# A two-layer graph kernel: another order of work in the passage from layer 0 to layer 1

**Profiler page.** The page is one execution under the profiler, slowest core; times in us unless marked ns, Lnnn a source line. Parts: engine busy times, 40 slices in busy tenths (PEclk is TensorE's granted clock), DMA queues, the critical chain, the costliest instruction groups (busy, mean ns, idle before and its releaser), DMA issues. The chain is left out here.

```text
span 1390.5 us, 42619 instructions
## 1 busy us (share of the span) xinstructions
PE 1233.6 (89%) x16661; PEld 1206.7 (87%) x16661; DVE 1134.7 (82%) x2361; ACT 863.3 (62%) x1518; POOL 207.4 (15%) x237
## 2 busy tenths in 40 slices
PE   0777878798998989898988798999999999999997
PEld 0777777798898989888888787999999999999997
DVE  6889888898998999888989667888778877677764
ACT  5522212554355445534543787999999999998891
POOL 3102332022022102201210213111111110000000
PEclk9999999999999999999999899999999999999999
DMA  9899999899999999999998103111111110000000
GB/s 317 343 414 413 415 413 419 340 364 385 372 363 385 393 388 359 409 361 373 365 376 333 31 1 101 40 38 38 38 38 38 39 39 17 17 17 17 9 1 10
DMA packets 78111, 306.87 MB, mean 221 GB/s; under 512 B 31376, under 2 KB 37584, under 8 KB 45264
## 3 DMA queue, kind: packets, MB, share of 16 engines
q1 hardware_dynamic: 53584, 287.73, 53.0%
q10 hardware_dynamic: 24448, 18.05, 4.3%
HBM read 290.64 MB, written 15.11 MB: 220 GB/s over the span
## 5 line engine op out<-in xcount | busy, mean ns | idle before, releaser
L374 PE MATMUL psum<-gparts,arena 128*128 128x195 bf16 x6784 | 588.3, 249 | 17.0 <-DVE arena L358 14.5
L374 PEld LDWEIGHTS psum<-gparts,arena 128*128 128x128 fp8e4 x6784 | 585.8, 98 | 19.1 <-issue 17.8
L323 ACT ACTIVATE arena<-arena,d_col 128x512 int8<-128x512 f32 x848 | 524.4, 710 | 43.7 <-DVE arena L355 41.8
L679 PE MATMUL psum<-arena 128*128 128x192 bf16 x4096 | 395.9, 260 | 7.9 <-DVE arena L471 6.1
L679 PEld LDWEIGHTS psum<-arena 128*128 128x128 fp8e4 x4096 | 367.7, 104 | 13.8 <-issue 9.3
L458 DVE TENSOR_SCALAR arena<-arena 128x2048 fp8e4<-128x2048 int32 x246 | 307.0, 1277 | 46.4 <-DMA arena<-adj 41.9
L823 ACT ACTIVATE arena<-psum 128x512 uint16<-128x512 f32 x128 | 76.3, 596 | 329.7 <-PE psum L662 329.7
L662 PEld LDWEIGHTS psum<-pack,arena 128*128 128x128 fp8e4 x4096 | 116.3, 96 | 127.4 <-issue 126.9
L662 PE MATMUL psum<-pack,arena 128*128 128x16 bf16 x4096 | 121.6, 169 | 114.4 <-DVE arena L458 101.5
L331 DVE TENSOR_SCALAR arena<-words 128x512 uint16<-128x512 uint16 (+1 forms) x424 | 102.5, 314 | 90.5 <-PE psum L374 86.0
L355 DVE TENSOR_TENSOR arena<-arena 128x2048 uint16<-128x2048 uint16 x106 | 129.9, 1226 | 28.5 <-ACT arena L323 24.2
(11 more groups left out here) (110 smaller groups left out, 678.5 us busy)
## 6 DMA issues: line engine op xcount, KB each, us to landing
arena<-adj SPq DMA_DIRECT2D x256, 1024.0 KB, 8.3
partial_sums<-gparts ACTq DMA_DIRECT2D x22, 390.0 KB, 7.8
arena<-partial_sums SPq DMA_DIRECT2D x11, 780.0 KB, 4.3
arena<-s_row SPq DMA_DIRECT2D x16, 256.0 KB, 3.3
pair_s<-s_row ACTq DMA_DIRECT2D x11, 256.0 KB, 9.1
arena<-x ACTq DMA_DIRECT2D x16, 128.0 KB, 7.4
x_rows<-arena ACTq DMA_DIRECT2D x16, 128.0 KB, 6.7
wh_rows<-arena ACTq DMA_DIRECT2D x16, 128.0 KB, 14.4
```

Of the source, the lines that this page charges most:

```text
L323: last = nc.scalar.activation(sign[:, h % 2, k, :], s_rows[:, par, :], ACT.Sign, bias=d_col[:, t:t + 1])
L374: last = nc.tensor.matmul(psum[:, 4 * par + b, g * 3 * DE:(g + 1) * 3 * DE], m[:, slot, (h % 2) * HC + k, b * P:(b + 1) * P].bitcast(FP8), ...
L679: last = nc.tensor.matmul(psum[:, bank, 0:3 * D], m8[:, t, :], h_parts[:, tt, :, :].rearrange("p c d -> p (c d)"), start=False, stop=(tt = ...
```

**Timings so far.**

| what | value |
|---|---|
| time, median of 3 runs | 1392.84 us |
| profiled execution: own time / span | 1392.38 us / 1390.5 us |
| TensorE busy (matmul) | 1233.6 us, 89% of the span |
| VectorE busy | 1134.7 us, 82% |
| ScalarE busy | 863.3 us, 62% |
| GpSimd busy | 207.4 us, 15% |
| mean granted TensorE clock | 0.962 |
| last multiply of layer 0 ends | 774.0 us |
| TensorE busy in 770 to 780 / 780 to 790 us | 4.13 of 10 / 8.21 of 10 us, granted clock 0.82 / 0.67 |
| first block's last VectorE instruction ends | 835.18 us |

**Reference program.**

```python
h = relu(layernorm(x))
x = x + ((adj == 1) @ h + h)              # layer 0
h = relu(layernorm(x))                    # layer 1
wh = h @ weight_w
e = leaky_relu((wh @ a_src)[:, None] + (wh @ a_dst)[None, :], 0.01)
attention = softmax(where(adj > 0, e, -1e9), axis=1)
x = x + attention @ wh + bias
```

**Patch.** VectorE spreads chunk 1 of superblock 0 and splits its half 2 inside the last turn's last step, not after it; splits of halves 5 and 7 each move up by one place. TensorE does halves 2 and 3 before `turn_h`, and one half between each two of the small products; half 7 comes before the mean, behind a wait for `g_built`. ScalarE takes the signs of half 3 in the last turn's last step; `take_exps` and `copy_s` of the last superblock but one move from the last turn to behind the last superblock's `root`.

```diff
@@ VectorE, body of a turn
                             if r == SPLIT_AT[n]:
                                 split_pair(sup, j)
+                        if last_turn(turn) and r == 7:
+                            edges_of(dve, 0, 0, 1, 1)
+                            split(dve, 0, 0, 2, 1)
@@ VectorE, after the turns
                 turns(dve, body)
                 add_parts(TURNS - 1, NB - 1)
                 add_x(NS - 1)
-                edges_of(dve, 0, 0, 1, 1)
-                split(dve, 0, 0, 2, 1)
                 centre(NS - 1)
                 split(dve, 0, 0, 3, 1)
                 scale(NS - 1)
                 edges_of(dve, 0, 0, 2, 1)
                 split(dve, 0, 0, 4, 1)
+                split(dve, 0, 0, 5, 1)
                 take_wh(NS - 1)
...
                 dve.sem_inc(d_abs_ready, 1)
-                split(dve, 0, 0, 5, 1)
                 edges_of(dve, 0, 0, 3, 1)
                 split(dve, 0, 0, 6, 1)
+                split(dve, 0, 0, 7, 1)
                 dve.wait_ge(g_built, done(NS))
...
                 dve.sem_inc(mean_sum_ready, 1)
-                split(dve, 0, 0, 7, 1)
                 edges_of(dve, 1, 1, 1, 1)
@@ TensorE, after the turns
-                multiply1(pe, 0, 0, 2, 1)
+                for h in range(2, 4):
+                    multiply1(pe, 0, 0, h, 1)
                 turn_h(NS - 1)
-                multiply1(pe, 0, 0, 3, 1)
+                multiply1(pe, 0, 0, 4, 1)
                 project(NS - 1)
-                multiply1(pe, 0, 0, 4, 1)
+                multiply1(pe, 0, 0, 5, 1)
                 turn_s(NS - 1)
-                for h in range(5, 7):
-                    multiply1(pe, 0, 0, h, 1)
-
+                multiply1(pe, 0, 0, 6, 1)
+                pe.wait_ge(g_built, done(NS))
+                multiply1(pe, 0, 0, 7, 1)
                 pe.wait_ge(s_copied, done(NS))
                 pe.wait_ge(mean_sum_ready, 1)
...
-                multiply1(pe, 0, 0, 7, 1)
                 pe.wait_ge(mean_taken, 1)
@@ ScalarE, body of a turn
                         if last_turn(turn) and r == 6:
                             signs(act, 0, 0, 2, 1)
+                        if last_turn(turn) and r == 7:
+                            signs(act, 0, 0, 3, 1)
...
-                        elif r == 6:
+                        elif r == 6 and not last_turn(turn):
                             take_exps(sup)
-                        elif r == 7:
+                        elif r == 7 and not last_turn(turn):
                             copy_s(sup)
@@ ScalarE, after the turns
                 store_x1(NS - 1)
-                signs(act, 0, 0, 3, 1)
                 root(NS - 1)
+                copy_s(NS - 2)
                 signs(act, 0, 0, 4, 1)
+                take_exps(NS - 2)
                 copy_turned(NS - 1)
-                signs(act, 0, 0, 5, 1)
+                for h in range(5, 7):
+                    signs(act, 0, 0, h, 1)
                 take_exps(NS - 1)
+                signs(act, 0, 0, 7, 1)
                 copy_s(NS - 1)
-                for h in range(6, NH):
-                    signs(act, 0, 0, h, 1)
                 for h in range(2, 6):
                     signs(act, 1, 1, h, 1)
```

**Estimate beforehand.** ScalarE was taken to set the first block's end: 16.6 us outside the signs, less 7.2 that stay (5.3 small work and DMA issues, 1.9 waits), saves about 9.4 us off the total. Predicted 1383.7 us, range 1379.5 to 1388.5.

**After the run.** Faster: a run takes 0.56% less time than it did.

The changed kernel took 1379.42 us, median of 8 runs (1377.62 to 1382.01); the kernel before took 1388.56 us in 8 runs (1379.23 to 1393.34). The ratio is 0.9944 with a 95% interval of 0.9923 to 0.9965: faster by 0.56%, or between 4.9 and 10.7 us (0.35% to 0.77%). The profiled execution took 1378.94 us, its span is 1377.1 us.

A forecast was written before the change was run, and what follows sets the result against it.

The forecast's parts named there:

- straight off the total: Passage and hand-over to the second block: all savings reach the total, as the matrix engine then runs 516.23 us without gap.
- The sum: ScalarE between 771.44 and its last signs: of 16.6 us outside the signs, 7.2 stay, about 9.4 us won.
- Two table loads of 1.28 us fall away: ScalarE's small work: square root follows square root, second exponential follows exponential, so two loads of 1.28 us go.
- The early split: VectorE ahead of the last reduce: first new chunk's spread and split fit into idle time; centring starts some 6 us sooner.
- every small product is ready before ScalarE asks for it: ScalarE's small steps after the turns: inputs are ready before it asks; 1.9 us of waits stay.
- one way to no gain: Second block: GpSimd's first add hangs on its own reduce, about 1392 us; within 0.5% was given 0.20.
- The slower way: Projected rows behind one more split: TensorE at lower clock delays exponentials some 6 us, about 1400 us; slower by over 0.5%: 0.04.
- Half 7: TensorE's half 7: gated by the last block of layer 1's operands by about 1 us, with slack.
- A rival that was tested: TensorE's clock: Follow-up theory, passage: gain comes from TensorE not pausing 7.66 us and running half 2 slowly; kept at work, 54 us or less.

The follow-up runs named there:

- the small work put back: Changed kernel with the last superblock but one's exponentials and copy of s put back into the last turn; passage 54.39 us, against 51.86 in the changed kernel.

**Why the prediction was right, and where it was not.**

**The main cause.** I call "passage" the stretch from the end of layer 0's last product to the end of the first block's last split on VectorE. Its end is set by ScalarE: nine groups of signs of about 5 us, and what stands between them (a group is one half of a chunk: superblock 0's halves 3 to 7 and superblock 1's halves 2 to 5). The passage became shorter by 9.30 us, from 61.16 to 51.86 us, because ScalarE stands still and loads tables less. Of the 9.3 us, 4.12 are a shorter wait for the turned s, a row that TensorE transposes and ScalarE copies (4.66 before, 0.54 after), 2.56 are two table loads and 1.70 the wait for the variance. The largest piece comes from the order of the signs: two more groups now stand ahead of ScalarE's last two small steps, one ahead of the exponentials and one ahead of the copy of s, where it waited 4.66 us. With that piece alone undone in the changed kernel 8.10 of the 9.30 us were lost; put alone into the kernel before it gained 4.23 us.

**What reached the end.** The prediction took every microsecond saved here straight off the total, because TensorE then runs some 516 us without a gap. TensorE's long run does start 29.62 us after the passage where it was 29.29 us, so 8.97 us reached it. But the run took 517.43 us in the trace after and 516.23 us in the one before, and from the start of the passage to the end of the span the two traces are 7.56 us apart. Over eight traces the run scatters from 516.10 to 517.43 us; no run shows that the change lengthens it.

**The sum was right.** The prediction said that of ScalarE's 16.6 us outside the signs 7.2 would stay, 5.3 of small work and 1.9 of waits, and 9.4 us be won. From the end of the signs before these nine groups (765.59) to the end of its last signs (817.45) it now takes 51.86 us; less the same 44.5 us of nine groups that is 7.3 us, with waits of 1.52 and 0.54 us for other engines' small products in it.

**Two table loads of 1.28 us fall away: right.** With the earlier superblock's exponentials and copy put back into the last turn, both loads came back and the passage grew by 2.53 us. The Trainium skill, page "ScalarE: Activation LUTs", section "Table sets: the hidden batching unit", gives the rule for it: do all the exponentials together and then all the square roots, since they lie in different sets. The trace agrees with the rule: the root at 771.99 us followed a root and the exponentials at 791.23 us followed exponentials, and neither had a load ahead of it.

**The early split: it fits, but it was made too much of.** The prediction began with the spread and split that go into VectorE's idle time, so that centring starts some 6 us sooner and "every small product is ready before ScalarE asks for it". The split did fit: it ended at 768.18, when the last product of layer 0 ended, and centring started 1.0 us into the passage and not 7.4. But alone, in the kernel before, it gained 1.92 us, too little for the total to show (ratio 1.0003, 0.9975 to 1.0031). An earlier variance alone is mostly eaten by the next waits: ScalarE still stood 4.66 us before the turned s. The prediction did not say that the products are ready in time because ScalarE asks for them later, behind two more groups of signs; that is the piece that the runs put first. In the changed kernel the same split is worth 4.91 us. Nor was every product ready: 1.52 us went to the turned rows and 0.54 us to the turned s.

**The parts don't add up, and that is the point.** Undone one at a time in the changed kernel, the split, the small work and the last order of signs cost 4.91 + 2.53 + 8.10 = 15.5 us, more than the whole gain. Done alone, the split and the order of signs gained 1.92 + 4.23 = 6.15 us, less than the whole; the small work and TensorE's order were not done alone. The pieces meet in the same waits: with only the order of signs put back, ScalarE waited 3.64 us for the projected rows, where the kernel before waited 0.45 us.

**GpSimd's reduce does not hold the hand-over.** The prediction named one way to no gain: if its first add in the second block had hung on its own reduce and not on the first block's end, nothing would have been won. That add came 834.88 - 820.04 = 14.8 us after the passage's end, before 849.20 - 835.18 = 14.0 us: it moved along. With the order of signs put back, and counted from the start of the passage, GpSimd's reduce started 4.6 us sooner than in the changed kernel (35.0 us for 39.6), but its add 7.6 us later (74.3 us for 66.7), again 14.3 us behind the passage's end. The add itself does stand in the chain from the passage to the long run, behind a load of partial sums and 8.22 us that the trace calls issue (7.59 us before).

**The slower way did not come.** It was that the projected rows, taken behind one more split, make the exponentials late when TensorE runs at its lower clock there. TensorE did wait 2.15 us for half 5 and did it in 7.26 us, but the exponentials ran 791.23 - 768.18 = 23.1 us into the passage, before 797.40 - 774.02 = 23.4 us. Half 7, which the prediction saw gated by the build of the last operands, followed half 6 with no wait. With the small work put back it did wait 2.44 us for that build, and ScalarE's last signs ran on without a gap, so the slack was there.

**A rival that was tested: TensorE's clock.** Before, TensorE stood still for 7.66 us and then did half 2 in 7.90 us; after, it did not pause and took 5.63. Given 80 products that nothing reads to bridge the pause in the kernel before, it did half 2 in 5.63 us too, and the passage shrank by 2.00 us, not by 9.30. So the clock is a term, not the main cause.

**The time.** 1383.7 us was forecast from a median of 1392.84 us in three runs, 9.1 us below that base; the eight runs have 1388.56 and 1379.42 us, also 9.1 us apart. The step was right and the base stood 4.3 us high. So the measured median lies 0.08 us below the low end of the stated range, 1379.5; the measured ratio on the forecast's own base gives 0.9944 x 1392.84 = 1385.0 us, inside it. That the two steps agree to a tenth is in part luck: the interval of the measured one is 4.9 to 10.7 us. Of the 13.4 us between the two profiled spans 5.84 us lie ahead of the passage and say nothing of the change. What TensorE's new order and VectorE's later splits are worth by themselves stays open.

**What to carry to other kernels.**

On an engine that sets the end, put one unit of independent work ahead of each small step whose input comes from another engine, so that the engine does not ask before the answer is there; bringing the input sooner, without that, may only move the wait to the next step. Judge such a change by the stretch that it touches, cut out by two events that both traces have: here the changes of 2 to 8 us agreed with the change in ScalarE's own waits and loads, while the totals of one kernel scattered by up to 15 us. And undo the parts one at a time as well as doing them alone, since in a chain of waits they don't add.

**What the runs showed of the hardware that was not expected.**

The start of the passage scattered from 766.52 to 775.48 us over the eight traces, 9 us, while the code ahead of the last turn's last steps was the same. The spans of one profile of each kernel, 13.4 us apart, would have told of a gain half as large again as the 9.1 us between the medians.

A pause of TensorE can cost more than its length. The windows of the kernel before, and then of the one with 80 more products (us, busy and count by engine, granted clock, share and rate of DMA):

```profile
774.00:781.70 7.70, 0.13 (x2) 0.00 (x0) 7.44 (x13) 6.26 (x10) 6.82 (x10) 0.65 0.18 69
781.70:789.70 8.00, 7.91 (x66) 7.55 (x67) 7.59 (x23) 5.41 (x10) 0.37 (x1) 0.70 0.00 0
```

```profile
768.00:775.00 7.00, 6.97 (x85) 6.73 (x82) 6.50 (x12) 5.31 (x10) 6.12 (x10) 1.00 0.20 76
775.00:782.00 7.00, 5.87 (x67) 5.70 (x68) 6.62 (x18) 5.29 (x9) 1.32 (x1) 1.00 0.01 2
```

In the stretch of the pause the granted clock is 0.65 of full on average and in that of half 2 behind it 0.70. Cut finer, it is 1.00 in 774 to 776 us, 0.50 from 778 to 786 us, through the pause and the first part of half 2, and 1.00 again in 788 to 790 us: the levels of 2.4 and 1.2 GHz. The 64 products take 7.90 us; with 80 products in place of the pause the clock stays at 1.00 and they take 5.63. The Trainium skill, page "TensorE: Matmul & The Clock Gate", section "Part 1: The HAM clock gate", says that the engine is throttled by default and that activity releases it. The trace agrees: it fell to 0.50 while TensorE stood still and rose to 1.00 while half 2 ran. In the kernel with the early split alone the price went along with the pause, from half 2 to half 3 (7.96 us).

Shorter pauses went either way. After 2.15 us half 5 took 7.26 us in the changed kernel, and after 2.16 us it took 5.63 us with the order of signs put back. After 3.02 us half 6 took 7.08 us in the kernel before, and after as long 5.63 us with the early split alone.
